# Layer 1's score maxima taken over 13 tiles of 128 queries of all heads

**Profile.** The page is one execution under the profiler, slowest core; times in us unless marked ns, Lnnn a source line. Parts: engine busy times, 40 slices in busy tenths (PEclk is TensorE's granted clock), DMA queues, the critical chain, the costliest instruction groups (busy, mean ns, idle before and its releaser), DMA issues.

```text
span 2376.9 us, 47948 instructions
## 1 busy us (share of the span) xinstructions
PE 2235.5 (94%) x17156; PEld 1390.7 (59%) x17156; DVE 1785.3 (75%) x4329; ACT 1227.5 (52%) x2725; POOL 778.3 (33%) x785
## 2 busy tenths in 40 slices
PE   7999999999999999999999898899999999999998
PEld 5565655665655555555555454565666666666666
DVE  5777777786777777777777677877778877777774
ACT  3766666554433333333333345666666666666553
POOL 3211111005556666565757574111111111111000
PEclk8999999999999999999999999999999999999999
DMA  5532222200001011010211133233223333332210
GB/s 136 173 102 71 62 71 56 68 24 36 27 23 49 23 49 45 27 45 27 71 36 36 35 80 128 71 111 78 73 77 94 84 83 80 82 81 79 63 31 3
DMA packets 56279, 154.12 MB, mean 65 GB/s; under 512 B 12732, under 2 KB 18948, under 8 KB 53484
## 3 DMA queue, kind: packets, MB, share of 16 engines
q1 hardware_dynamic: 56044, 151.06, 22.1%
HBM read 123.76 MB, written 27.06 MB: 63 GB/s over the span
## 4 chain that ended last, share of the span: by engine, by line
PE 72%; DVE 14%; ACT 6%; issue 6%; POOL 1%; DMA 0%; DVEq 0%; SPq 0%; ACTq 0%; POOLq 0%
PE bank L1072 10%; PE bank L1125 10%; PE bank L1100 7%; PE bank L1025 6%; PE bank L1079 6%; DVE mxp L1921 5%; PE bank L948 4%; PE bank L887 4%; PE bank L1023 3%; PE bank L767 3%; PE bank L1077 3%; PE bank L738 2%; PE bank L914 2%; PE bank L1113 2%; ACT P L1390 1%
## 5 line engine op out<-in xcount | busy, mean ns | idle before, releaser
L1921 DVE TENSOR_REDUCE mxp<-bank 100x1 f32<-100x482 f32 x1152 | 744.5, 654 | 252.1 <-PE bank L1025 148.1
L1390 ACT ACTIVATE P<-bank 128x400 f32<-128x400 f32 x1224 | 598.7, 505 | 555.0 <-PE bank L1079 505.4
L697 POOL TENSOR_TENSOR accP<-accP,P 128x400 f32<-128x400 f32 x352 | 366.6, 1041 | 315.1 <-ACT P L1378 278.4
L1025 PE MATMUL bank<-KS,qreg 97*128 97x482 bf16 x1152 | 425.4, 369 | 21.8 <-DVE mxp L1921 15.9
L1378 ACT ACTIVATE P<-P 128x400 f32<-128x400 f32 x312 | 167.3, 536 | 513.5 <-DVE P L1946 500.7
L1079 PE MATMUL bank<-qreg,KS 128*128 128x200 bf16 x2304 | 390.9, 251 | 9.5 <-ACT qreg L1407 6.2
L1917 DVE CUSTOM_DVE_ANT_0 early<-bank,early 100x482 f32<-100x482 f32 x384 | 246.7, 656 | 93.6 <-PE bank L1025 87.3
L1125 PE MATMUL bank<-P,vreg 128*128 128x400 f32 x768 | 313.0, 503 | 0.6 <-issue 0.2
L1079 PEld LDWEIGHTS bank<-qreg,KS 128*128 128x128 bf16 x2304 | 208.6, 100 | 166.2 <-ACT P L1390 46.8
L1100 PE MATMUL bank<-P,vreg 128*32 128x300 f32 (+1 forms) x4608 | 258.2, 341 | 1.1 <-ACT P L1390 0.6
L1946 DVE TENSOR_TENSOR P<-bank,shifts 128x400 f32<-128x400 f32 x288 | 164.7, 572 | 123.8 <-PE bank L1072 121.6
(11 more groups left out here) (257 smaller groups left out, 3413.9 us busy)
## 6 DMA issues: line engine op xcount, KB each, us to landing
KS<-scratch_k SPq DMA_DIRECT2D x288, 90.4 KB
KS<-scratch_odd SPq DMA_DIRECT2D x288, 90.4 KB
ctxT<-in_ctxT SPq DMA_DIRECT2D x31, 768.0 KB, 4.3
scratch_k<-kpreg SPq DMA_DIRECT2D x11, 1084.5 KB, 4.8
scratch_odd<-kpreg SPq DMA_DIRECT2D x11, 1084.5 KB, 5.1
switch_w<-in_swq SPq DMA_DIRECT2D x8, 1280.0 KB, 5.4
switch_w<-in_swv SPq DMA_DIRECT2D x8, 1280.0 KB, 5.8
vreg<-in_ctxN SPq DMA_DIRECT2D x8, 768.0 KB, 4.2
```

The source lines that it names most:

```text
L697: pool.tensor_tensor(dst, dst, src, ALU.add).then_inc(*did("p_added", s, g, c))
L1025: mm = pe.matmul(dst, qreg[0:BIAS_ROW + 1, t % 2, own], KS[0:BIAS_ROW + 1, h // 2, cols], start=True, stop=True)
L1390: act.activation(P[0:CW, n, :], bank[c % 2][0:CW, 0:GW], ACT.Exp).then_inc(*did("exp", s, g, c))
L1921: V_.reduce_max(mxp[:, GH * g + i, ch:ch + 1], src, AX).then_inc(*did("max_chunk", t, n))
```

**Old kernel.**

| | before |
|---|---|
| time, median of 3 runs | 2388.98 us (2387.08 to 2390.13) |
| profiled execution's own time | 2378.71 us |
| its span | 2376.9 us |
| PE busy | 2235.5 us (94%) |
| DVE busy | 1785.3 us (75%) |
| ACT busy | 1227.5 us (52%) |
| POOL busy | 778.3 us (33%) |
| layer 1's own scores (L1072), first to last start | 537.9 to 1410.5 us |

**Computes.**

```python
B, L, _ = x.shape                       # 8, 100
q = (x @ Wq).reshape(B, L, H, DH).transpose(0, 2, 1, 3)        # H = 16, DH = 64
k = (context @ Wk).reshape(B, R, H, DH).transpose(0, 2, 1, 3)  # R = 1444
v = (context @ Wv).reshape(B, R, H, DH).transpose(0, 2, 1, 3)
scores = jnp.einsum('bhld,bhrd->bhlr', q, k) * SCALE
attn = jax.nn.softmax(scores, axis=-1)
out = jnp.einsum('bhlr,bhrd->bhld', attn, v)
```

**Change tried.** For layer 1 the queries of all 16 heads, which lie side by side in 1,600 columns, are cut into 13 tiles of 128 (the last begins at column 1500). Each tile has three products, one for each third of the context: 39 in a slot, where there were 48. The first group of a slot still has 12 steps with a product; each later one has 9, and at its steps 2, 6 and 10 of the lane there is none, neither on PE nor on DVE. The maxima lie in `mxt` and, joined and negated, in `MT`, with the query in the tile as the partition; a group's shifts are spread by four products that take columns of the identity out of the tiles that the group overlaps. The banks 2 and 3 take turns by the number of the product in the slot.

```diff
+TILES = 13
+PAUSES = (2, 6, 10)
+def max_piece(n):
+    g, k = divmod(n, CT)
+    if g and k in PAUSES:
+        return None
+    return divmod(n if g == 0 else CT + 9 * (g - 1) + k - sum(p < k for p in PAUSES), NCH)
+def tile_at(i):
+    return min(128 * i, (H - 1) * T)
+def tiles_of(g):
+    return slice(3 * g + 1 if g else 0, 3 * g + 4)
+def shift_parts(g):
+    parts = []
+    for i in range(TILES):
+        lo = max(GW * g, tile_at(i))
+        hi = min(GW * (g + 1), tile_at(i + 1) if i < TILES - 1 else H * T)
+        if lo < hi:
+            parts.append((i, lo - tile_at(i), hi - tile_at(i), lo - GW * g))
+    return parts
...
-            if t < SLOTS:
+            if t < SLOTS and layer(t) == 1:
+                piece = max_piece(n)
+                if piece:
+                    put(("max", t, n), 2 + (NCH * piece[0] + piece[1]) % 2)
+            elif t < SLOTS:
                 put(("max", t, n), 2 + n % 2 if two else (2, 3, 5)[turn % 3])
...
+                if l == 1 and not max_piece(n):
+                    return
...
                 own = slice(h * T, h * T + 128)
+                if l == 1:
+                    tile, ch = max_piece(n)
+                    own = slice(tile_at(tile), tile_at(tile) + 128)
...
-                    for n in range(4):
-                        mm = pe.matmul(dst[:, n * T:(n + 1) * T],
-                                       MZ[:, 2 * g + n // 2, n % 2, 1 + n % 2:2 + n % 2].to_broadcast([T, 128]),
-                                       identb[0:T, 0:T], start=True, stop=True, skip_group_check=True)
+                    for i, lo, hi, to in shift_parts(g):
+                        mm = pe.matmul(dst[:, to:to + hi - lo], MT[:, i:i + 1].to_broadcast([128, 128]), identb[:, lo:hi],
+                                       start=True, stop=True, skip_group_check=True)
...
+                if l == 1:
+                    piece = max_piece(n)
+                    if not piece:
+                        return
+                    tile, third = piece
+                    dve.wait_ge(*seen("max_scores", t, n))
+                    V_.reduce_max(mxt[:, tile, third:third + 1], bank[TENANTS["max", t, n][0]][:, 0:CH], AX
+                                  ).then_inc(*did("max_chunk", t, n))
+                    if k == GH * NCH - 1:
+                        dve.wait_ge(*seen("max_chunk", t, n))
+                        V_.tensor_reduce(MT[:, tiles_of(g)], mxt[:, tiles_of(g), :], AX, ALU.max, negate=True).then_inc(*did("maxima", t, g))
+                    return
```

More of the change, by code:

```diff
@@ L373, in build @@
         mxp = sb("mxp", [T, H, NCH])
+        mxt = sb("mxt", [128, TILES, NCH])
+        MT = sb("MT", [128, TILES], BF16)
         MZ = sb("MZ", [T, PAIRS, 2, 3], BF16)
```

**Predicted.** The prediction took layer 1 to be bound by PE's stream of products: 2389 us less 14.5 for PE, less 1 for DVE, plus 1.5 for the bank and the end gave 2375 us, range 2370 to 2380 us.

**Effect.** The kernel now needs 0.6% less time.

The kernel after takes 2371.94 us (median of 4 runs, 2371.17 to 2373.2) against 2388.03 us (4 runs) before: 16.1 us less, a ratio of 0.994 over all runs (95% interval 0.9925 to 0.9956, that is 10.5 to 17.9 us; the medians alone give 0.9933). On another occasion, beside 18 runs of the kernel before (2385.0 us), 7 runs of the kernel after gave 2371.36 us, a ratio of 0.9951 (0.9932 to 0.997).

What follows compares the result with a forecast made beforehand.

Steps and rivals of the forecast that it cites:

- PE's term: Layer 1: 72 products leave PE, 9 in each of 8 slots, at 0.20 to 0.21 us each: 14.4 to 15.1 us less.
- the 1.5 us set against them: Layer 1: 1.5 us added to the sum for the shared bank between slots and the idle PE time at the layer's end.
- the end of layer 1: Where layer 1 ends PE already has idle time, which may swallow another 1 us of the gain.
- What leaves PE's stream should leave the time, nearly one for one: Layer 1: products taken off PE shorten the time almost fully if nothing takes their place, 14.4 to 15.1 us.
- DVE's 47 us lie off the path; at best a microsecond or two: Layer 1: DVE loses 72 reductions of 0.66 us, 47 us off the path; waits for DVE shorten by a microsecond or two.
- The 97 us that the prediction called a slot: Layer 1: the stretch taken as a slot, with PE busy for 95.36 us and DVE for 72.21 us.
- The turn of the banks: Layer 1, slot borders: last and next first product share a bank; PE may wait in 8 places, 0 to 2 us.
- The way to the other side: Layer 1, steps without side work: each pause becomes a wait, double bank use adds 5 us: 2394 us; chance of slower 0.04.

**Why the prediction was right, and where its sum was not.**

**The main cause.** The kernel got faster because 72 products of 0.20 us left a stretch of the program that PE's stream bounds, and, in a smaller part, because 72 reductions left DVE's queue at the one place where DVE holds PE up, the first steps of slots 10 to 15. Three runs separate the parts. With PE's 72 products put back and DVE's reductions left out, layer 1, from the first to the last start of its scores, was 870.1 us long, against 872.4 us before and 862.6 us after. With DVE's reductions put back and PE's products left out it was 865.3 us. With both put back it was 872.9 us. So of 9.8 us about 7.1 us are PE's and 2.3 to 2.7 us DVE's, and nothing else in the change gains.

**The direction and the time were right**: 2375 us was forecast, between 2370 and 2380 us, and 2371.94 us measured. The parts of the sum were off, and the close hit is in part luck: PE's term was twice too large, DVE's too small, of the 1.5 us set against them only the end of layer 1 showed, and the timed difference of 16.1 us holds about 6 us that layer 1 does not explain.

**"What leaves PE's stream should leave the time, nearly one for one" (14.4 to 15.1 us) was too large.** The price of a product was right: at step 2 of groups 1 and 2 (a slot is four groups of 12 steps) each one left out gave 0.20 us. But with DVE's reductions put back the 72 were worth 7.1 us, half of that. Two things are missing.

First, two of a slot's nine products lie in a stretch whose length DVE sets, from step 10 of group 3 to step 5 of the next slot. It took 11.73 to 11.76 us before, and as much with the products left out and DVE's reductions put back; without the reductions it took 11.17 to 11.19 us, with the products or without. Before, DVE was busy for 9.23 of 9.30 us in it (960.3 to 969.6 us). The two products there were worth nothing alone: that is 2 times 0.20 us a slot.

Second, at step 6 of groups 0 to 2 and step 10 of groups 0 and 1 the product had covered something; with the two at step 2, these are the other seven, which gave 0.90 us of 1.4 us. Behind it PE could load the next float32 weights, or sit out a wait for side work, without loss. At step 6 of group 1, in the kernel before, the scores' first product starts 0.22 us after that of the maxima, with its weights loaded meanwhile; after, load and product begin together, and the two products take 0.94 us instead of 0.83 us, so 0.11 us of the 0.22 us go back (start, us, engine, line; the kernel before, then after):

```profile
1002.52 0.56 PE L1145 MATMUL bank<-Osb,wide_w 128*64 128x100 f32 x8
1003.01 0.10 PEld L1023 LDWEIGHTS bank<-kpreg,qreg 128*128 128x128 bf16 x1
1003.01 0.38 PE L1023 MATMUL bank<-kpreg,qreg 128*128 128x482 bf16 x1
1003.02 0.40 PEld L1072 LDWEIGHTS bank<-kreg,ctxT 128*128 128x128 f32 x2
1003.23 0.83 PE L1072 MATMUL bank<-kreg,ctxT 128*128 128x400 f32 x2
```

```profile
1000.38 0.56 PE L1190 MATMUL bank<-Osb,wide_w 128*64 128x100 f32 x8
1000.88 0.30 PEld L1117 LDWEIGHTS bank<-kreg,ctxT 128*128 128x128 f32 x2
1000.88 0.94 PE L1117 MATMUL bank<-kreg,ctxT 128*128 128x400 f32 x2
```

At step 10 of group 1 the side work's product had waited for DVE's copy of qt_odd under the product of the maxima; after, PE waits for that copy in the open and 0.12 us of 0.20 us go back (timeline of after):

```profile
1009.10 0.56 DVE L1574 COPY qt_odd<-bank 128x400 f32<-128x400 f32 x1
...
1009.72 0.25 PEld L989 LDWEIGHTS bank<-switch_w,xnT_F 128*100 128x100 f32 x2 [0.50 <-DVE qt_odd L1574]
```

That the step decides is shown by the run with the same 39 products but the pauses at steps 0, 1 and 2: in groups 1 and 2 every product left out gave 0.20 us. Layer 1 was 858.7 us long, 3.9 us shorter than after, 0.69 us in each inner slot (10 to 14). Only 0.30 us of these are the cover: six products gave 1.20 us where seven had given 0.90 us. The rest lies in DVE's stretch, which three reductions instead of two had left.

The Trainium skill ("TensorE: Matmul & The Clock Gate", section "Step-by-step: what each phase is for") says that the next tile's weights load while the present product runs. The rows agree where a product of 400 or 482 columns goes ahead, and the load behind the eight products with 64 weight columns, at 1000.88 us, was not hidden.

**"DVE's 47 us lie off the path; at best a microsecond or two" was too small.** They are worth 2.3 to 2.7 us, nearly all in the first steps of slots 10 to 15, where a reduction of 1.55 us of the feed-forward, a reduction of the maxima and the subtraction that PE waits for stand in one queue. The step that failed was to judge the engine by 97 us of a slot, where DVE is busy for 74%, and by PE's own waits: the waits there stand mostly on the rows of the weight loads (0.67 us before one load of the maxima; 5.9 us in ten waits over five slots, where the list of PE's own waits has 1.6 us), which the list of PE's waits leaves out. The 97 us that the prediction called a slot were also only a stretch of one; a slot is 108.8 us long.

**The turn of the banks, 0 to 2 us, cost nothing that shows**: at steps 32 and 33 of slots 9 to 14, where the last product of one slot and the first of the next use the same bank, the step times of before and after are equal to 3 ns, and with products and reductions both put back the new form cost 0.5 us in all of layer 1. **The end of layer 1, 1 us**, was right: the last slot is 0.36 us shorter where the inner ones are 1.36 us shorter.

**The way to the other side** was that pauses would turn into waits and the bank would add 5 us. Pauses did turn partly into waits or uncovered loads, for about a third of PE's gain outside DVE's stretch (seven products of 0.20 us gave 0.90 us), but layer 1 lost nothing by them.

**What stays open.** Layer 1 explains 9.8 us; the timed medians differ by 16.1 and 13.6 us, with intervals of 10.5 to 17.9 and 7 to 16 us. Outside layer 1, two traces of one and the same kernel differ by 5 us, mostly by short stretches at 1.2 GHz that stand in one and not in the other; a slot with one of them more is 1.0 to 1.6 us longer. The 15 slots that no such stretch touches in any of the eight traces (7 and 18 to 31) have the same length in all of them to 0.1 us, but for two: slot 7 is 0.2 us shorter where its one product is left out, and slot 24 is 0.36 us shorter in the four traces without DVE's 72 reductions; why, no run shows. That makes about 10.5 us of the change in the traces.

The timed runs agree once the clock is taken into account. At a mean granted clock of 0.991, on the same occasion, the kernel before took 2382.4 to 2383.2 us (three runs) and the kernel after 2370.8 and 2371.4 us (two runs). A straight line through the 88 timed runs of the experiments, with one slope for the clock and one step for each kernel, puts the kernel after 11.6 us under the kernel before, give or take 1.0 us; this is an estimate. So some 10.5 to 12 us are the change, and the rest of the 16.1 us stays unexplained.

**What to carry to other kernels.**

An instruction taken out of a full stream is worth its distance to the next start only where the one behind it is ready and loaded: where it had covered a weight load or a wait, part comes back, so choose the place of the gap by what stands behind it (0.20 us at some steps here, 0.01 to 0.16 us at others, nothing where DVE set the time). An engine at 75% of the span can be full for the ten microseconds that matter; look at windows of a few steps, and at the rows of weight loads, before calling it off the path. To price a change that touches two engines, put the work of one back as a filler, then of the other, then of both: the sum closes or it doesn't.

**What was not expected of the hardware.**

The granted clock fell to 1.2 GHz for a few microseconds at places that differ between executions of the same kernel. In the first trace of the kernel before it stayed at 1.00 from 156.4 to 159.6 us; in the second it was at 0.50 there. What PE did before was the same: at the same place of the program (149.81 to 156.01 us in the first trace, 150.00 to 156.20 us in the second) it was busy for 4.24 of 6.20 us in both. The slot took 63.08 us instead of 61.52 us. The Trainium skill ("TensorE: Matmul & The Clock Gate", section "What's actually happening") says that the window in which the activity is looked at runs freely and doesn't restart with the kernel; that would let one program fall in one execution and not in the next, as these two traces have it, but no run here shows the window.

A reduction of 482 float32 elements took DVE 648 ns from SBUF (median, in two halves of 241) and, from PSUM, 655 ns on 128 partitions and 653 ns on 100 (means).
